# A row sum moved ahead of a take, a shorter head, and one chunk of the last image moved from VectorE to ScalarE

## What was changed

The call of `sum_first_row(t + 2)` on ScalarE is moved from behind `take(t, 3)` to ahead of it. At position 7 of the last image, ScalarE seeds the chunk and takes it, where VectorE took it with `x` added. In `fix_top` GpSimd copies the top row as soon as the first third's sum is there, ahead of the wait for the left neighbours. In the head the first piece of `add_left` (12 rows) is cut into two of 6 rows, and one of the products that nobody reads is left out.

```diff
--- before.py
+++ after.py
@@ -66,6 +66,8 @@
         return range(CHUNKS) if t == LAST else (0, 1, 6, 2, 3, 7, 4, 5, 8)
 
     def kind(t, q):
+        if t == LAST and q == CHUNKS - 2:
+            return SEEDED
         return ADDED if t == LAST and q % KINDS == MIXED else q % KINDS
 
     def taken(t, q, by_dve):
@@ -383,9 +385,9 @@
                 if soon:
                     square(t + 1, 3)
                     take(t, 2)
-                    take(t, 3)
                     if later:
                         sum_first_row(t + 2)
+                    take(t, 3)
                     seed(t, 6)
                     square(t + 1, 4)
                     store(t, 0)
@@ -409,9 +411,11 @@
                     take(t, 3)
                     seed(t, 6)
                     store(t, 0)
+                    seed(t, 7)
                     store(t, 1)
                     take(t, 6)
                     store_last(6)
+                    take(t, 7)
                     store_last(7)
             for j in range(THIRDS):
                 wait_stored(act, LAST - 1, j)
@@ -472,16 +476,17 @@
 
             def fix_top(t):
                 s = s_rows(t, 0, 0, TROWS)
-                pool.wait_ge(lefts_added, 4 * t + 3)
+                pool.wait_ge(first_summed, t + 2)
+                nc.gpsimd.tensor_copy(s[:, 0, :], top[t % 2][:, 0, :]).then_inc(s_ready[0], 1)
+                pool.wait_ge(lefts_added, 4 * t + 4)
                 nc.gpsimd.tensor_tensor(s[:, 1:TROWS, 0:2], s[:, 1:TROWS, 0:2], edge[t % 2][:, 1:TROWS, :],
                                         ALU.add).then_inc(s_ready[0], 1)
-                nc.gpsimd.tensor_copy(s[:, 0, :], top[t % 2][:, 0, :]).then_inc(s_ready[0], 1)
-                pool.wait_ge(s_ready[0], S_STEPS[0] * t + 1)
+                pool.wait_ge(s_ready[0], S_STEPS[0] * t + 2)
                 nc.gpsimd.tensor_tensor(s[:, 1, :], s[:, 1, :], top[t % 2][:, 1, :], ALU.add).then_inc(s_ready[0], 1)
 
             def fix_middle(t):
                 s = s_rows(t, 1, 0, TROWS)
-                pool.wait_ge(lefts_added, 4 * t + 4)
+                pool.wait_ge(lefts_added, 4 * t + 5)
                 nc.gpsimd.tensor_tensor(s[:, :, 0:2], s[:, :, 0:2], edge[t % 2][:, TROWS:2 * TROWS, :],
                                         ALU.add).then_inc(s_ready[1], 1)
 
@@ -648,7 +653,8 @@
                 add_first(j, 0)
                 add_first(j, 1)
             sum_last_row(0)
-            start_top(0)
+            add_left(0, 0, 1, MIDDLE // 2)
+            add_left(0, 0, 1 + MIDDLE // 2, MIDDLE - 1 - MIDDLE // 2)
             take_var(0)
             take_dev(0)
             refine_rstd(0)
@@ -738,7 +744,7 @@
                 pe.wait_ge(w_ready, t + 1)
                 pe.wait_ge(s_ready[j], S_STEPS[j] * (t + 1))
                 if how == SEEDED:
-                    pe.wait_ge(seeded, t * 3 + q // KINDS + 2)
+                    pe.wait_ge(seeded, t * 3 + -(-q // KINDS) + 2)
                 elif t or q >= KINDS:
                     wait_taken(pe, *place_before(t, q))
                 if how == MIXED:
@@ -781,7 +787,7 @@
                 wait_x(pe, 0, j)
                 stay_busy(j, HPIX, THIRDS - j)
             mix_stats(0)
-            stay_busy(2, 0, 2)
+            stay_busy(2, 0, 1)
             pe.wait_ge(params_in, 16)
             mix_hidden(0)
             mix_gate(0)
```

## The computation

```python
v = _gn(x)                                             # 32 groups, mean and variance per image
y = sigmoid(relu(v.mean(axis=(2, 3)) @ w_fc1.T) @ w_fc2.T)
xg = v * y[:, :, None, None]
xw = xg.reshape(b, c, n).transpose(0, 2, 1) @ gcn_w    # 128 x 128 weights
# edges: from the pixel above, from the pixel to the left, self; norm = dinv[src] * dinv[dst]
out = segment_sum(xw[:, src, :] * norm[None, :, None], dst) + gcn_b
return x + out
```

## The kernel as it stood

| what | us |
|---|---|
| median of three runs | 725.87 (724.58 to 725.93) |
| the profiled execution | 723.21, span 721.2 |
| PE busy | 706.0 (98%) |
| DVE busy | 699.6 (97%) |
| ACT busy | 661.2 (92%) |
| POOL busy | 360.9 (50%) |
| PE on the chain that ended last | 93% of the span |
| 350 to 500 us: PE, DVE, ACT busy | 149.71, 148.75, 142.29 of 150 |
| HBM traffic | 419 GB/s over the span |

### Its profile

How to read it: one execution, slowest core, us unless ns; L and a number is a source line. 1 busy time by engine, 2 the same in 40 slices (tenths; PEclk the granted TensorE clock), 3 DMA queues, 4 the chain that set the end, 5 groups by cost and what they waited for, 6 DMA issues and landing times.

```text
span 721.2 us, 8042 instructions
## 1 busy us (share of the span) xinstructions
PE 706.0 (98%) x1806; PEld 320.9 (44%) x1806; DVE 699.6 (97%) x781; ACT 661.2 (92%) x1082; POOL 360.9 (50%) x549
## 2 busy tenths in 40 slices
PE   6999999999999999999999999999999999999996
PEld 2444444444444444444444444444444444444442
DVE  6999999999999999999999999999999999999995
ACT  6899999999999999999999999999999999999972
POOL 2645655445655445654446654446554446554460
PEclk9999999999999999999999999999999999999999
DMA  9999999999999999999999999999999999999958
GB/s 369 427 416 430 427 432 426 429 429 429 429 428 431 427 430 426 431 428 428 429 427 431 427 432 427 427 430 427 432 425 431 428 428 431 426 430 429 425 245 338
DMA packets 28990, 302.84 MB, mean 420 GB/s; under 512 B 3216, under 2 KB 3472, under 8 KB 4880
## 3 DMA queue, kind: packets, MB, share of 16 engines
q1 hardware_dynamic: 14832, 151.79, 49.7%
q10 hardware_dynamic: 14112, 150.54, 49.1%
HBM read 151.32 MB, written 150.99 MB: 419 GB/s over the span
## 4 chain that ended last, share of the span: by engine, by line
PE 93%; ACT 1%; issue 1%; DVE 0%; DVEq 0%; ACTq 0%
PE ps L751 68%; PE ps L756 22%; PE ps_mean L713 2%; ACT junk L279 1%; PE ps_gate L732 1%; PE ps_gate L720 0%; PE ps_gate L725 0%; ACT x_slots L339 0%; DVE x_slots L581 0%; DVE x_slots L589 0%; DVEq L77 0%; ACTq L347 0%; ACT row_junk L286 0%; ACT ps L334 0%; ACTq L210 0%
## 5 line engine op out<-in xcount | busy, mean ns | idle before, releaser
L751 PE MATMUL ps<-s_ring,w_scaled 128*128 128x512 f32 x1152 | 542.3, 599 | 0.3 <-issue 0.3
L751 PEld LDWEIGHTS ps<-s_ring,w_scaled 128*128 128x128 f32 x1152 | 211.6, 190 | 231.2 <-issue 230.1
L279 ACT ACTIVATE junk<-x_slots,shift 128x1536 bf16<-128x1536 f32 x192 | 300.5, 1565 | 4.6 <-DMA x_slots<-in_x 1.4
L339 ACT ACTIVATE x_slots<-ps,bias 128x1024 f32<-128x1024 f32 x189 | 208.1, 1102 | 14.8 <-PE ps L751 14.4
L560 DVE TENSOR_TENSOR s_ring<-s_ring,x_slots 128x1140 f32<-128x1140 f32 (+3 forms) x128 | 219.1, 1712 | 0.0
L533 DVE SCALAR_TENSOR_TENSOR s_ring<-x_slots 128x2976 f32<-128x2976 f32 (+1 forms) x62 | 204.6, 3300 | 0.5 <-POOL s_ring L480 0.5
L756 PE MATMUL ps<-x_slots,w_plus_eye 128*128 128x512 f32 x372 | 192.5, 599 | 0.0
L581 DVE SCALAR_TENSOR_TENSOR x_slots<-ps,bias,x_slots 128x1024 f32<-128x1024 f32 x98 | 125.1, 1276 | 3.5 <-PE ps L751 3.5
L485 POOL TENSOR_TENSOR s_ring<-s_ring,edge 128x64 f32<-128x64 f32 x32 | 11.8, 369 | 224.0 <-DVE s_ring L560 224.0
L431 POOL TENSOR_TENSOR stats<-x_slots 128x1 f32<-128x1 f32 x32 | 104.8, 3275 | 10.4 <-DMA x_slots<-in_x 10.4
L451 POOL TENSOR_SCALAR half_col<-x_slots 128x96 f32<-128x96 f32 x32 | 108.4, 3386 | 0.0
(11 more groups left out here) (59 smaller groups left out, 356.4 us busy)
## 6 DMA issues: line engine op xcount, KB each, us to landing
out<-x_slots ACTq DMA_DIRECT2D x95, 1536.0 KB, 20.4
x_slots<-in_x SPq DMA_DIRECT2D x93, 1536.0 KB, 15.0
x_slots<-in_x SPq DMA_DIRECT2D x5, 768.0 KB, 8.2
out<-x_slots ACTq DMA_DIRECT2D x2, 512.0 KB, 4.8
x_slots<-in_x SPq DMA_DIRECT2D x1, 576.0 KB, 3.9
out<-x_slots SPq DMA_DIRECT2D x2, 256.0 KB, 4.6
params<-in_params SPq DMA_DIRECT2D x1, 256.5 KB, 11.1
x_slots<-in_x SPq DMA_DIRECT2D x1, 192.0 KB, 2.7
```

Source lines behind the costliest of these rows:

```text
L279: nc.scalar.activation(junk[:, :], x_third(t, 0, h * HPIX, HPIX), ACT.Square, bias=of(shift, t), accum_out=stat(t, SQUARES + h)).then_inc( ...
L339: nc.scalar.activation(x_chunk(t, q), ps_chunk(q), ACT.Identity, bias=of(bias, t)).then_inc(act_took, 1)
L751: last = nc.tensor.matmul(bank, w_scaled[t % 2][:, :], s_third(t, j, pixel, BANK), start=how != SEEDED, stop=how != MIXED, skip_group_chec ...
```

## On the chip

About level: a run takes 0.17% less time than it did.

Over 15 runs each, the changed kernel took 723.64 us (722.36 to 724.82) and the kernel before 724.91 us (723.22 to 725.93). The ratio is 0.9983, with a 95% interval of 0.9976 to 0.9991. That is 1.27 us faster, where about 3.2 us were forecast; a change within 0.2% had been given a chance of 0.20, and one of over 0.2% 0.74. The kernel before was 0.96 us lower over 15 runs than over its first three, from which the forecast had started.

The account below looks back on a forecast made before the run. The prediction took a loop of TensorE, take, seed, squares and mixing to set the period. Gains of 2.5 us (images), 0.7 (head) and 0.2 (tail) made 3.4, trimmed to 3.2 us for the head: 722.7 us, range 719.6 to 725.2.

Parts of the forecast that it names:

- The loop: Mid-kernel: TensorE, take, seed, squares and mixing set the period; the row sum sits in it and fits a 0.25 us wait.
- 0.08 us an image, 2.5 us in all: Repeating images: row sum moved ahead of the take gains 0.08 us each, over 31 images, as the seed awaits the take's end.
- Head, 0.7 us: Kernel start: fewer unread passes free the first hidden product earlier and shorter VectorE pieces let GpSimd finish sooner; 0.7 us gained.
- Tail, 0.2 us: Kernel end: ScalarE's take is 1.11 us against 1.28 and VectorE is free for the last banks; 0.2 us gained.
- The way to the other side: First chunks at low clock, row sum waiting for its load delays the take, period unmoved: 727.5 us; chance of slower 0.06.

## Afterwards

### Why the direction was right and the size too large

The main cause of the 1.27 us: the row sum, moved into a wait of ScalarE, shortens the loop that sets the time of an image. In the three traces with the row sum in its old place (the kernel before, and it with one product less or with the shorter pieces alone), 29 images took 631.76, 631.41 and 631.54 us, and TensorE's matmuls were busy 149.71 to 149.80 of 150 us; in the three with it moved (the row sum moved alone, the changed kernel with the product put back, and the changed kernel), 29 images took 630.10, 630.21 and 629.48 us, and TensorE's matmuls were busy all of the 150 us. The mean times differ by 1.64 us. A loss of about 0.27 us that the move brings in the first image leaves 1.4 us, and the medians moved by 1.27 us (0.9983, 0.9976 to 0.9991). Moved alone, the row sum brought 1.06 us (724.06 against 725.12 us), with an interval of 0.9981 to 1.0003 that does not part from 1 by itself; what shows the cause is the period in the traces and the two runs below.

**The loop: right.** The prediction said that take, seed and squares on ScalarE and the mixing of the statistics on TensorE set the period, though ScalarE is the least busy of the three large engines. With a second row sum ahead of the take an image took 21.87 us instead of 21.71, though ScalarE was idle 8% of the time in the changed kernel, and the idle time ahead of the mixing's weight load grew by the same 0.16 us, from 0.77 to 0.93. With no row sum at all it took 21.71 us, as with one, the load's idle time stayed at 0.77 us, and the take waited 0.26 us for TensorE in its place. So work in front of the take is free up to that wait and counts beyond it. With the row sum moved TensorE's matmuls show no gap (their ends are modelled), so by the traces there is no more to be had from this loop. That the mixing waits for ScalarE's last square is named by the profile where the wait is long: in the changed kernel with the product put back it was 0.44 us in one image. The loads are not what sets the period, though the queues moved 429 GB/s in these stretches: behind the head only the last row sum ever shows a wait for one.

The Trainium skill, in "Perfetto Trace Analysis", section "Identifying the Most-Contended Engine", says to optimize the engine with the highest occupancy first, and not to judge TensorE by its matmul busy share. Here that points to VectorE (97%); the gain came from the order on an engine at 92%, found through a gap of TensorE. Its section "Optimization Strategy" goes on to look for such gaps, and for what blocks the engine in them.

**0.08 us an image, 2.5 us in all: too large.** The move frees only what the row sum had added between take and seed, since the seed must now wait for the take's end. That was right, and near in size: take to seed went from 1.28 to 1.21 us, take to mixing from 5.97 to 5.91 us. The 29 intervals of the one pair of profiles differ by 2.28 us, 0.08 us an image; by the means of three traces each it is 1.64 us, 0.06 us an image. What failed is that 31 images gain alike. The row sum runs in 30 images. In the first of them it costs instead: with TensorE ahead, the take waited for nothing, and the row sum in front of it added its full 0.27 us (read from one pair of traces).

**Head, 0.7 us: wrong.** The prediction took two causes for it, one unread product less in front of the first hidden product and GpSimd ready sooner. With the product left out alone the kernel took 725.05 us against 725.12. With the VectorE pieces and GpSimd's copy changed alone it took 725.97 us against 725.12 (1.0002 to 1.0027). In the changed kernel GpSimd was ready only 0.21 us sooner, counted from the sum over the last loaded piece: its step on the top row started 0.16 us behind VectorE's last pair of pieces and took 2.08 us, until they ended, where the same step took 0.36 us before. Before, the step ahead of it had stood beside that pair, and had taken 2.14 us, where it took 0.27 us in the changed kernel; so the shorter pieces only changed which step is held up. And TensorE idled 1.50 us in front of the hidden product, after which its clock was 0.50 of full, the 1.2 GHz level; the first chunk started 8.80 us after that sum, against 8.75. The prediction priced the product at the half clock of the one execution it had read (0.87 us a pass); in the changed kernel the passes there ran at full clock (two in 1.10 us) and were no obstacle.

**Tail, 0.2 us: wrong.** ScalarE's take is shorter and VectorE was free 3.01 us ahead, but the last bank is complete only with TensorE's last pass. From the start of TensorE's last stretch to the end it is 21.76 us before and 21.78 us after. An engine freed just before the end gains nothing when the last input is what everyone waits for. No run changed the tail alone.

**The way to the other side.** The prediction feared a low clock in the first chunks, a row sum that waits for its load, and a period that does not move. The second came in one image of 30: moved ahead of the take, the last row sum waited 0.47 us for its load in the changed kernel with the product put back, and that image took 22.20 us instead of 21.70; with the row sum moved alone the wait was 0.15 us, and in the changed kernel's own trace none is recorded. The period of the others moved. The low clock did come, but the change did not bring it. In each of the eight traces some stretch between 17 and 29 us ran at the lower level. In the kernel before it fell on the unread products (four passes in 3.49 us), and the first chunk's four passes took 1.96 us; the changed kernel with the product put back was alike (3.66 and 1.96 us). With the row sum moved alone, whose head is that of before, those four unread passes took 1.96 us, and the first chunk's 3.55 us. So the profile of before, from an execution 1.7 us below its median, was a favourable one to start from; how many of its executions have the slow first chunk is not known. The mean clock does not tell, as these two traces both have 0.997.

Whether the lower clock costs time is answered in two ways that are not reconciled. With the product left out alone every execution had a mean clock of 0.991 to 0.994, against 0.994 to 0.998 before, and the medians were 725.05 and 725.12 us. But among the executions of one kernel the low ones were slower: with no row sum, 721.33 to 722.35 us at 0.997 and 723.73 to 723.94 at 0.990; with the shorter pieces alone, 723.86 to 725.25 us above 0.994 and 725.70 to 727.24 at it. Why leaving out the product has no price is open, as is whether the shorter pieces cost time by themselves.

**The number.** The forecast of 722.7 us came within 0.94 us of the 723.64 measured, and that is in part luck: of the 3.2 us forecast only 1.27 came, and the kernel before was itself 0.96 us lower than the 725.87 from which they were taken off.

### What to carry to other kernels

A small step can be hidden in a wait, but first look at what it was hiding in its old place: here 0.27 us of work gave back 0.06 to 0.08 us, because it had filled the time in which the next step waits for the one before. Check the first and the last round apart from the middle: the wait that hid the row sum in the repeating images was missing in the first image, the last row sum had to wait for its load, and the end was set by the last input alone. And when one profile is all there is, compare its own time with the median before pricing a head of a few microseconds from it, and look at where the low clock fell in it.

### What the runs showed of the hardware

The same head program ran at two speeds. With the clock at 1.00 the first chunk's four passes took 1.96 us, at 0.50 they took 3.55 to 3.75 us; the kernel before had the first, and a kernel with the same head the second. In the one the granted clock was 0.57 from 17 to 21 us and 1.00 from 21 to 29 us, in the other 1.00 from 17 to 21 us and 0.50 from 25 to 27 us.

ScalarE started a seed 1.19 to 1.21 us after the start of the take it waits for (361.59 and 362.80 us in the changed kernel), and work that waits for nothing 1.00 us after the start of a take (33.19 and 34.19 us in the first image, with the product put back). So most of the 0.27 us of work between take and seed had lain in time in which the seed waited anyway.

GpSimd's step with one input, 0.36 us alone, took 2.08 us behind a pair of VectorE additions of 2.09 us, and in the repeating images the copy of the top row, moved ahead of its wait, took 1.74 us beside a VectorE addition of 1.74 us where it had taken 0.26. The Trainium skill, in "SBUF — State Buffer", section "SBUF: two separate sides", says that a VectorE instruction with two SBUF inputs and a GpSimd instruction that reads SBUF exclude each other for the whole instruction; the trace agrees with these numbers.
